# Cross-attention's orders of work on five engines laid out anew, and the maxima's three rows moved by one transfer

**Profiler page.** One profiled execution on the slowest core, in us unless ns is written; L12 is line 12 of the kernel. 1 busy time (PEld: TensorE's weight loads), 2 busy tenths in 40 slices (PEclk: granted clock), 3 DMA queues, 4 the chain that ended last, 5 costly groups with the idle time before them and its releaser, 6 DMA issues. The chain is left out here.

```text
span 3469.0 us, 75242 instructions
## 1 busy us (share of the span) xinstructions
PE 3084.8 (89%) x22162; PEld 2127.0 (61%) x22354; DVE 2388.1 (69%) x5422; ACT 1726.1 (50%) x3331; POOL 755.9 (22%) x1022
## 2 busy tenths in 40 slices
PE   5999999999999999995888888888888399899998
PEld 3666666666666666663555666666665244588887
DVE  3666666666666666663777777777777588777776
ACT  2444444444444444442555555555555178644444
POOL 3211112111111121111222222222222044311111
PEclk9999999999999999996888777778888699999999
DMA  6667677676676776753666556566665178655554
GB/s 86 103 100 104 98 98 104 99 103 100 101 102 99 99 103 98 105 84 72 123 124 121 121 122 125 123 126 124 122 122 120 63 270 305 254 182 190 196 188 145
DMA packets 383696, 444.55 MB, mean 128 GB/s; under 512 B 93712, under 2 KB 309904, under 8 KB 383632
## 3 DMA queue, kind: packets, MB, share of 16 engines
q1 hardware_dynamic: 383632, 443.75, 62.3%
HBM read 146.81 MB, written 117.44 MB: 76 GB/s over the span
## 5 line engine op out<-in xcount | busy, mean ns | idle before, releaser
L430 ACT ACTIVATE probs<-bank 128x512 f32<-128x512 f32 (+2 forms) x896 | 509.9, 570 | 321.4 <-PE bank L337 314.9
L333 PE MATMUL bank<-mask,ident_b 128*128 128x512 bf16 (+2 forms) x1600 | 583.6, 368 | 67.5 <-DVE negmax L475 40.9
L475 DVE TENSOR_REDUCE negmax<-bank 128x2 f32<-128x512 f32 (+2 forms) x896 | 557.1, 645 | 59.0 <-PE bank L337 58.4
L1400 PE MATMUL bank_f<-w2q,hq 128*128 128x256 f32 x2048 | 444.0, 380 | 7.0 <-ACT hq L1415 7.0
L1400 PEld LDWEIGHTS bank_f<-w2q,hq 128*128 128x128 f32 x2048 | 390.3, 191 | 60.4 <-ACT hq L1415 7.1
L959 DVE TENSOR_REDUCE negmax<-bank 128x4 f32<-128x480 f32 x512 | 325.7, 648 | 129.7 <-PE bank L775 129.4
L905 ACT ACTIVATE probs<-bank 120x512 f32<-120x512 f32 x512 | 290.4, 593 | 246.7 <-PE bank L786 243.3
L786 PE MATMUL bank<-qst,kst 99*120 99x256 bf16 x1024 | 249.4, 346 | 109.0 <-DMA qst<-nmT 108.6
L337 PE MATMUL bank<-kst,qst 96*128 96x256 bf16 (+1 forms) x2048 | 333.0, 253 | 13.3 <-issue 9.9
L337 PE MATMUL bank<-qst,kst 99*128 99x256 bf16 (+1 forms) x2048 | 332.3, 253 | 3.9 <-issue 0.2
L333 PEld LDWEIGHTS bank<-mask,ident_b 128*128 128x128 bf16 x1792 | 172.7, 96 | 196.0 <-DVE negmax L475 95.6
(11 more groups left out here) (166 smaller groups left out, 5027.5 us busy)
## 6 DMA issues: line engine op xcount, KB each, us to landing
hidden_scratch<-hid SPq DMA_DIRECT2D x96, 512.0 KB, 2.7
back<-hidden_scratch SPq DMA_DIRECT2D x96, 512.0 KB, 5.2
qst<-part0q SPq DMA_DIRECT2D x192, 130.0 KB, 3.8
kst<-part0k SPq DMA_DIRECT2D x192, 130.0 KB, 4.5
qst<-part0q SPq DMA_DIRECT2D x192, 128.0 KB, 3.8
xT<-in_xT SPq DMA_DIRECT2D x64, 260.0 KB, 2.8
qst<-part1q SPq DMA_DIRECT2D x128, 130.0 KB, 5.0
kst<-part1k SPq DMA_DIRECT2D x128, 130.0 KB, 5.7
```

What stands on the lines that cost most here:

```text
L333: nc.tensor.matmul(bank[:, 0:nh * cols], ident_b[:], (mask0, mask1)[t][:, 0:nh, :], start=True, stop=False, skip_group_check=True)
L430: nc.scalar.activation(probs[u][:], e_bank[i % 2][:, 0:nh * cols], ACT.Exp, scale=float(dh) ** -0.5).then_inc(probs_ready, 1)
L475: nc.vector.tensor_reduce(negmax[:, t, h0:h0 + nh], s_bank[i % 2][:, 0:nh * cols].rearrange("p (h k) -> p h k", k=cols), AX.X, ALU.max, ne ...
L1400: last = nc.tensor.matmul(banks[2 + c.parity][:, t * d:(t + 1) * d], hq[j % 2][:, i, t * P:(t + 1) * P], w2q[:, 2 * j + i, :], start=(j + ...
```

**Old kernel.**

| what | before |
|---|---|
| median of 3 runs | 3468.25 us (3466.59 to 3468.55) |
| the profiled execution's own time | 3470.79 us |
| its span | 3469.0 us |
| TensorE matmul busy | 3084.8 us (89%) |
| VectorE busy | 2388.1 us (69%) |
| ScalarE busy | 1726.1 us (50%) |
| mean granted TensorE clock | 0.919 |

**Task.**

```python
q = query.reshape(b, sq, h, d); kv = key_value.reshape(b, skv, h, d)      # 16 heads of 16
qh = jnp.einsum('bshd,hed->bshe', q, wq) + bq
kh = jnp.einsum('bthd,hed->bthe', kv, wk) + bk
vh = jnp.einsum('bthd,hed->bthe', kv, wv) + bv
scores = jnp.einsum('bshd,bthd->bhst', qh, kh) / jnp.sqrt(jnp.asarray(d, qh.dtype))
attn = jax.nn.softmax(scores, axis=-1)
ctx = jnp.einsum('bhst,bthd->bshd', attn, vh)
x = _layernorm(x + ctx.reshape(b, sq, e) @ wo.T + bo, axis=-1)
```

**Change tried.** The four lists of cross-attention are replaced, and SyncE's step issues its transfers in another order. In both attention layers one transfer moves the 48 rows of the transposed maxima, where three moved 16 each; the counts that wait for it go from 48 to 16. The work of the engines stays the same.

```diff
-CROSS_PE = """x s s e x2t e s q s e s e pv s wo e s e s v pv e e pv nm k pv"""
-CROSS_ACT = """k x e p2k x2t e q e p2q e e e ln e e nm xo"""
-CROSS_DVE = """k s tb s norm s t2 s q s s y s s bn v ta newton peak"""
-CROSS_POOL = """p3k resid p3q neg"""
+CROSS_PE = """s s x s x2t s e e s q e s e wo e s s e pv v e e pv pv nm pv k"""
+CROSS_ACT = """k x p2k x2t e e q e e p2q e e e e ln nm xo"""
+CROSS_DVE = """tb s s k s norm s t2 peak s q s y s s bn v ta newton"""
+CROSS_POOL = """p3k p3q neg resid"""
...
             def step(ahead, new, front, attend, end, last):
-                if new is not None:
-                    b = new
-                    lone_wait(sp, ready, n_const, (p1_ready, b.count(2, 1)), (st_done, b.count(units, -2 * units)))
-                    place(b, 1, 0)
                 if ahead is not None:
                     a = ahead
-                    lone_wait(sp, ready, n_const, (x_done, a.count(1, -2)), (resid_ready, a.count(1, -2)))
-                    sp.dma_start(xin[a.slot][:], x_in[a.n].rearrange("(p t) e -> p t e", t=qt)).then_inc(x_loaded[a.slot], 16)
-                if new is not None:
-                    lone_wait(sp, ready, n_const, (p2_ready, b.count(2, 1)))
-                    place(b, 1, 1)
-                if ahead is not None:
                     lone_wait(sp, ready, n_const, (v_done, a.count(1, -2)))
                     sp.dma_start(cT[a.slot][:], cT_in[a.n]).then_inc(c_loaded[a.slot], 16)
                 if last is not None:
                     o = last
                     lone_wait(sp, ready, n_const, (xo_ready, o.count(2, 2)))
                     sp.dma_start(x_out[o.n].rearrange("(p t) e -> p t e", t=qt), xo[o.slot][:]).then_inc(x_stored[o.slot], 16)
-                    lone_wait(sp, ready, n_const, (x2T_ready, o.count(1, 1)))
-                    sp.dma_start(xT_out[o.n], x2T[o.slot][:]).then_inc(xT_stored[o.slot], 16)
+                if ahead is not None:
+                    lone_wait(sp, ready, n_const, (x_done, a.count(1, -2)), (resid_ready, a.count(1, -2)))
+                    sp.dma_start(xin[a.slot][:], x_in[a.n].rearrange("(p t) e -> p t e", t=qt)).then_inc(x_loaded[a.slot], 16)
                 if new is not None:
+                    b = new
+                    lone_wait(sp, ready, n_const, (p1_ready, b.count(2, 1)), (st_done, b.count(units, -2 * units)))
+                    place(b, 1, 0)
+                    lone_wait(sp, ready, n_const, (p2_ready, b.count(2, 1)))
+                    place(b, 1, 1)
                     lone_wait(sp, ready, n_const, (p3_ready, b.count(2, 1)))
                     place(b, 1, 2)
...
                     place(b, 0, 2)
+                if last is not None:
+                    lone_wait(sp, ready, n_const, (x2T_ready, o.count(1, 1)))
+                    sp.dma_start(xT_out[o.n], x2T[o.slot][:]).then_inc(xT_stored[o.slot], 16)
                 if front is not None:
                     f = front
                     lone_wait(sp, ready, n_const, (nmT_ready, f.count(1, 1)))
-                    for p in range(3):
-                        sp.dma_start(qst[f.slot][srows + p:srows + p + 1, :, :],
-                                     nmT[p * heads:(p + 1) * heads, :]).then_inc(nm_loaded[f.slot], 16)
+                    sp.dma_start(qst[f.slot][srows:srows + 3, :, :],
+                                 nmT[:]).then_inc(nm_loaded[f.slot], 16)
...
                 if u == 0:
-                    pe.wait_ge(nm_loaded[b.slot], (b.turn + 1) * 48)
+                    pe.wait_ge(nm_loaded[b.slot], (b.turn + 1) * 16)
```

More of the change, by code:

```diff
@@ L440, in step @@
                         act.wait_ge(nm_done, b.count(1, 1))
-                        wait(act, nm_loaded[(b.slot + 2) % 3], (b.turn + (1 if b.slot else 0)) * 48)
+                        wait(act, nm_loaded[(b.slot + 2) % 3], (b.turn + (1 if b.slot else 0)) * 16)
                         nc.scalar.activation(nmT[:], f_bank[1][:].bitcast(BF16)[0:3 * heads, 0:wide], ACT.Copy).then_inc(nmT_ready, 1)
```

**Effect.** The edit saved 2.4% of the run time.

| what | before | after |
|---|---|---|
| median | 3468.27 us (4 runs, 3466.59 to 3468.55) | 3385.29 us (4 runs, 3382.37 to 3388.82) |
| ratio, with its 95% interval | | 0.9762 (0.9745 to 0.9779) |
| the profiled execution's own time, span | 3470.79, 3469.0 us | 3382.37, 3380.6 us |
| TensorE busy, ScalarE busy | 3084.8, 1726.1 us | 3007.0, 1749.4 us |
| mean granted TensorE clock | 0.919 | 0.94 |

A forecast was written before the change was run, and what follows sets the result against it. TensorE, stopping for the maxima's transfer, set the 17.0 us cross-attention step; afterwards VectorE's work and waits were to hold it at about 15.4 us. 1.6 us x 64 = 102 us less gave 3366 us, 8 in 10 between 3300 and 3450.

The forecast's parts named there:

- The mechanism: Cross-attention step: TensorE's 1.78 us stop for the maxima's transfer costs twice, with the clock at 0.51 for 6.8 us after it.
- The stop should go: Cross-attention: some 4.5 us of TensorE work between the maxima's transpose and the scores reading them removes the 1.78 us stop.
- the rival named in the forecast: Cross-attention: q lands late, TensorE stops there instead, clock stays low; step 17.3 us, 3488 us in all; slower given 0.14.
- The landing of q's last part: Cross-attention, within the rival: q's last part, issued at 2019.45, lands some 4 us later, perhaps after the next step wants it.
- VectorE doesn't allow that: Cross-attention: VectorE, busy 12.59 us a step and still waiting for output projection and scores, forbids 11.9 us; about 15.4 expected.
- The two terms taken off: Cross-attention step: 1.8 us of stop and about 3.3 us of the 6.8 us at half clock, leaving 11.9 us.
- One transfer takes about 1 us off: Cross-attention: one transfer replacing three issued over 1.83 us shortens the 3.1 us from first issue to scores by about 1 us.
- Nothing in self-attention: Self-attention: nobody waits for the maxima's transfer there, so no change in time was counted.

**Why the prediction was right.**

**The cause.** Cross-attention's new orders made the kernel faster. With them alone, and the three transfers as before, it took 3377.8 us against 3469.8, and a step of that stage fell from 16.87 to 15.52 us (15.42 with the one transfer as well). They do it in two ways that work into each other. The chain through the maxima (last scores, their maxima, the split in three, the transpose, the transfer, the next scores) no longer closes the step: two more score units and one more transpose stand between the transpose of the maxima and the scores that read them, and the rows are first read some 6.3 us after they are sent, where 2.7 to 3.2 us are needed. And the half-clock stretch of a step went from 6.8 to 3.4 us, so that TensorE's matmuls take 12.70 us of a step and not 14.30.

The single transfer isn't without effect: with the old orders it alone took the kernel from 3469.8 to 3408.1 us, some three quarters of the gain of the whole change, with fewer half-clock stretches in cross-attention. On top of the new orders it adds nothing: 3385.3 us with it and 3377.8 without.

**How much of it is the clock.** Held at full clock by matmuls without use in its stops, the kernel before takes 15.25 us a step and the kernel after 14.17. So the low clock costs the old orders at least 1.62 us of a step and the new ones 1.25. Of the 1.46 us gained at most 1.09 are a shorter chain, from the orders and the transfer together, and at least 0.37 the clock. Up to 0.6 us of that 1.09 may be the added matmuls standing in the old order's way. With one transfer and nothing added the old orders took 14.90 us in the 32 of 63 steps that ran at full clock, which puts the orders' own share at full clock nearer 0.7 us; closer than this the split isn't settled.

**The forecast of 3366 us, measured 3385.** The step came out as forecast, about 15.4 us and 15.42 measured, but not by the terms it was made of, as the next two paragraphs show: that it fits so well is luck. The mechanism held that a stop of TensorE costs a second time through the clock. A saving of 1.6 us in 64 steps was put at 102 us; the step before was 16.87 us in the mean and not 17.0, and from the first to the last copy of the maxima's transpose the stage gave 91.9.

**"The stop should go".** The wait for the maxima's rows went, the stop didn't. TensorE's idle time of a step is 2.72 us where it was 2.57, and 2.14 us of it is a wait for q's last part. That was the rival named in the forecast, and its mechanism came: q's projection, three parts and six transfers take 11.4 us, and 4.3 us from the first scores to the next projection complete the circle. Its size was wrong. It was said to make a step 17.3 us; in the step followed here the new circle is 15.7 us with a half-clock stretch of 3.4 us in it, and still shorter than the old one. The landing of q's last part, put at some 4 us, was too short: it is used 5.3 us after its issue.

**"VectorE doesn't allow that".** The forecast took 1.8 us of stop and 3.3 us of half clock off a step, came to 11.9 us, and went back up to 15.4 because of VectorE. This step failed: a right total came out of a wrong limit. VectorE is busy 12.5 us of a step (787.55/63) of 15.42, and TensorE keeps it waiting, 71.2 us in 46 steps for scores alone. What holds the step is q's chain and the clock: with matmuls without use filling the wait for q, so that the clock stayed at 1.00, the step fell to 14.17 us with the same work for VectorE. The two terms taken off were too large: the stop only moved, and the clock, held at 1.00, gave 1.62 us of the old step and 1.25 of the new one, not 3.3. VectorE's busy time does forbid 11.9 us, but no run came near it.

**"One transfer takes about 1 us off".** Mis-sized. One transfer of 48 rows is used 2.7 to 3.0 us after its issue, three issued one after the other took 3.1 to 3.2: some 0.3 us. It is issued in 0.77 us instead of 1.83, but its rows land later: each of the three landed 1.9 us after its own issue (median), and the one is used 2.7 us after at the soonest. In the kernel after it hardly counts, because nobody waits there.

**Nothing in self-attention.** Wrong by the 7 us that this stage got longer, 1513.0 to 1520.0 us in the traces. It is the single transfer: in the three kernels with it the stage took 1520.0, 1521.5 and 1522.9 us, in the four with three transfers 1513.0, 1511.7, 1512.4 and 1511.1. In the kernel after the normalisation on VectorE now meets GpSimd's addition of the residual in some steps. Two steps of its timeline, the first without and the second with the meeting:

```profile
1174.14 0.76 DVE L491 TENSOR_TENSOR o_norm<-o_turn,rsum 128x256 f32<-128x256 f32 x2
1174.82 0.68 DVE L474 TENSOR_REDUCE negmax<-bank 128x2 f32<-128x512 f32 x1
1174.90 1.27 POOL L282 TENSOR_TENSOR xb<-xb,b_o 128x512 f32<-128x512 f32 x1 [6.55 <-DMA xb<-in_xr]
...
1198.10 1.84 DVE L491 TENSOR_TENSOR o_norm<-o_turn,rsum 128x256 f32<-128x256 f32 x2
1198.33 1.33 POOL L282 TENSOR_TENSOR xb<-xb,b_o 128x512 f32<-128x512 f32 x1 [5.95 <-DMA xb<-in_xr]
```

The pair of VectorE instructions takes 1.84 us where GpSimd's addition starts within it, and 0.76 where it starts after it. In the kernel after 16 of 63 such pairs took over 1.2 us, all of them with the addition beside them; with the old orders and one transfer it was 20 of 62, and with three transfers 2 and 1 of 63 (old and new orders). The means of one, in the kernel after and with the new orders and three transfers (busy us, mean ns):

```profile
L491 DVE TENSOR_TENSOR o_norm<-o_turn,rsum 128x256 f32<-128x256 f32 x124 | 63.8, 555 | 2.1
L492 DVE TENSOR_TENSOR o_norm<-o_turn,rsum 128x256 f32<-128x256 f32 x126 | 49.0, 430 | 2.2
```

In the kernel after SyncE is done with the maxima sooner and issues the residual's load 1.8 to 2.4 us after it began to move them, where it was 2.8 to 3.4 with three transfers, and the addition starts sooner. The Trainium skill, "GPSIMD Engine Reference", section 1 "Specifications", says that GpSimd shares its SBUF interfaces with VectorE and that they contend where VectorE reads two SBUF inputs; this case's trace agrees, with 1.84 us against 0.76. That this meeting is all of the 7 us is argued from the sums, not shown by a run.

**What to carry to other kernels.**

When a stop of TensorE is taken away, look for the next chain that closes the loop, and add up both before and after: here the maxima's chain gave way to q's, and idle time per step stayed what it was. Split a step's time into busy, idle and granted clock; where the clock falls after each stop, a few matmuls without use put into the stop tell what the clock costs (1.25 us of 15.42 here) and what the order itself costs, as far as the added work stands in nobody's way. A transfer that is issued in less time also moves the work that follows it on the same queue, and can make two engines meet that had missed each other.

**What the runs showed of the hardware.**

Added work made the kernel faster: nine matmuls a step with no use took it from 3385 to 3303 us, because in cross-attention the granted clock then stayed at 1.00, that is 2.4 GHz, where it had fallen to 1.2 in nearly every step. The Trainium skill, "TensorE: Matmul & The Clock Gate", Part 1 "The HAM clock gate", says that the default state is the throttled one and that activity releases it; this case's traces agree as far as activity goes, with 0.88 in the stage without the added matmuls and 1.00 with them.

With the old orders, one transfer in place of three, whose rows came only some 0.3 us sooner, moved the stage's mean clock from 0.81 to 0.92 and a step by 1.19 us. And the steps of one kernel, the old orders with seven added matmuls ahead of the maxima's rows, came in two lengths, 15.5 to 16.1 us at a clock of 1.00 and 17.3 to 18.4 us at 0.81 to 0.90.
